# Mixture of eight experts: every expert over every token, or each token tile through its own expert

**Profiler page.** One profiled execution on the slowest core, in us unless ns is written; L12 is line 12 of the kernel. 1 busy time (PEld: TensorE's weight loads), 2 busy tenths in 40 slices (PEclk: granted clock), 3 DMA queues, 4 the chain that ended last, 5 costly groups with the idle time before them and its releaser, 6 DMA issues. The chain is left out here.

```text
span 2548.7 us, 42867 instructions
## 1 busy us (share of the span) xinstructions
PE 2154.3 (85%) x13567; PEld 1727.1 (68%) x13567; DVE 1590.7 (62%) x3654; ACT 1199.0 (47%) x3168; POOL 656.4 (26%) x749
## 2 busy tenths in 40 slices
PE   2689988999988868999889997999999876887876
PEld 1466666888866546666678886888888754655553
DVE  6688884544445668888464444666666653667653
ACT  1155553333325615556333333777777632556641
POOL 0133333101124513333301110000001132556641
PEclk6799999899988979999989998999999997989987
DMA  0000000211005100000021100000000001723301
GB/s 24 29 25 25 25 29 25 67 50 49 33 18 97 22 29 25 25 25 29 25 67 50 49 33 13 26 13 12 12 12 21 26 0 44 168 39 44 51 2 40
DMA packets 83699, 89.26 MB, mean 35 GB/s; under 512 B 10197, under 2 KB 62969, under 8 KB 83577
## 3 DMA queue, kind: packets, MB, share of 16 engines
q1 hardware_dynamic: 83576, 87.72, 13.9%
HBM read 69.34 MB, written 9.96 MB: 31 GB/s over the span
## 5 line engine op out<-in xcount | busy, mean ns | idle before, releaser
L897 POOL TENSOR_TENSOR prob<-prob,share 128x128 f32<-128x128 f32 (+3 forms) x256 | 184.7, 722 | 356.2 <-DVE share L942 355.7
L1428 DVE TENSOR_TENSOR prod<-gated,ps 128x512 f32<-128x512 f32 x128 | 87.9, 686 | 279.9 <-ACT gated L1349 278.6
L1723 ACT ACTIVATE prob<-ps,shift 128x256 f32<-128x256 f32 (+3 forms) x384 | 189.5, 501 | 152.0 <-DVE shift L1779 150.4
L1349 ACT ACTIVATE gated<-ps 128x512 f32<-128x512 f32 x128 | 76.7, 600 | 360.8 <-PE ps L38 360.8
L1890 PE MATMUL ps<-ident,prob 128*128 128x128 f32 x864 | 142.6, 296 | 75.5 <-ACT pt L1733 38.5
L36 PE MATMUL ps<-xt_hi,up_hi 128*128 128x512 f32 x512 | 205.4, 401 | 0.0
L37 PE MATMUL ps<-xt_hi,up_lo 128*128 128x512 f32 x512 | 205.0, 400 | 0.0
L38 PE MATMUL ps<-xt_lo,up_hi 128*128 128x512 f32 x512 | 204.8, 400 | 0.0
L999 ACT ACTIVATE pt_hi<-ps 128x128 fp32r<-128x128 f32 (+3 forms) x256 | 112.6, 440 | 188.7 <-PE ps L1054 188.7
L1779 DVE TENSOR_REDUCE shift<-ps 128x2 f32<-128x512 f32 (+2 forms) x192 | 144.5, 753 | 65.0 <-PE ps L1878 64.7
L1043 PE MATMUL ps<-kt,qt 128*128 (+4 forms) x512 | 182.3, 439 | 0.0
(11 more groups left out here) (389 smaller groups left out, 6231.6 us busy)
## 6 DMA issues: line engine op xcount, KB each, us to landing
raw<-in_L_ffn_w SPq DMA_DIRECT2D x48, 512.0 KB, 4.0
qp<-packs SPq DMA_DIRECT2D x48, 256.0 KB, 8.6
packs<-nat SPq DMA_DIRECT2D x16, 512.0 KB, 12.4
at<-in_L_ffn_wq SPq DMA_DIRECT2D x32, 128.0 KB, 2.2
vg_hi<-v_hi SPq DMA_DIRECT2D x16, 256.0 KB, 2.7
vg_lo<-v_lo SPq DMA_DIRECT2D x16, 256.0 KB, 2.9
kp<-packs SPq DMA_DIRECT2D x32, 128.0 KB, 4.0
late<-in_L_ffn_wo SPq DMA_DIRECT2D x2, 1536.0 KB, 6.7
```

The lines of the kernel that those rows point to most:

```text
L897: nc.gpsimd.tensor_tensor(prob[:, d, 0:keys(n)], prob[:, d, 0:keys(n)], share[:, d, :].to_broadcast([P, keys(n)]), ALU.mult).then_inc(p_no ...
L1723: last = A(prob[:, n % RING, e, 0:width], ps[:, SB + 2 * (n % 2) + e, 0:width], ACT.Exp, bias=shift[:, n % RING, e:e + 1], accum_out=total ...
```

**Old kernel.**

- time, median of 3: 2545.56 us (2543.56 to 2546.81)
- the profiled execution: 2550.45 us, its span 2548.7 us
- TensorE busy: 2154.3 us (85%)
- VectorE busy: 1590.7 us (62%)
- ScalarE busy: 1199.0 us (47%)
- GpSimd busy: 656.4 us (26%)
- mean granted TensorE clock: 0.924
- DMA: 89.26 MB, mean 35 GB/s

**Reference program.**

```python
def rmsnorm(x, w):
    var = jnp.mean(jnp.square(x), axis=-1, keepdims=True)
    return x * jax.lax.rsqrt(var + EPS) * w
...
logits = xt @ gate_w                      # xt 1024x256, gate_w 256x8
topv, topi = jax.lax.top_k(logits, 2)
probs = jax.nn.softmax(topv, axis=-1)
w = jnp.zeros_like(logits)
for kk in range(2):
    w = w + jax.nn.one_hot(topi[:, kk], 8) * probs[:, kk:kk + 1]
for e in range(8):
    h = jax.nn.silu(xt @ w1[e]) * (xt @ w3[e])   # w1, w3 256x512
    out = out + w[:, e:e + 1] * (h @ w2[e])      # w2 512x256
```

**Patch.** The first layer fills a DRAM buffer `slots` of 23 tiles of 128 rows with zeros. `experts` now does the normalisation itself, with the loads of all eight experts' weights issued in it, and keeps the normalised rows. It ranks every token within its two experts (triangular and all-ones matmuls), gives each expert whole tiles, and writes each row to its two slots in DRAM by 16 indirect transfers of 128 rows. Each of the 23 tiles is read back, transposed, split, taken through the expert that owns it (its number is read from SBUF into a register of each engine), and stored to DRAM. The weights are split once per tile. At the end 16 indirect transfers gather the rows, and two operations per token tile weight and add them. `x` and `u` are added on GpSimd.

```diff
+        SLOTS = (2 * TOK - EXPERTS) // P * P + EXPERTS * P
+        self.slots = nc.dram_tensor("slots", (SLOTS, D), F32, kind="Internal").ap()
+        self.back = nc.dram_tensor("back", (SLOTS, D), F32, kind="Internal").ap()
...
+            nc.gpsimd.memset(blank[:, :], 0.0).then_inc(blank_ready, 1)
+        @block.sync
+        def _(sp):
+            sp.wait_ge(blank_ready, 1)
+            sp.dma_start(core.slots.rearrange("(t p) d -> p t d", p=P),
+                         blank[:, :].unsqueeze(1).to_broadcast([P, core.slots.shape[0] // P, D])).then_inc(blanked, 16)
+            sp.wait_ge(blanked, 16)
...
+    TILES = (K * TOK - E) // P + E
+    LINES = DC * F
+    UP, HT, XT, DOWN, RANK, COUNT = 0, 2, 3, 4, 5, 6
+    slots_d, back_d = core.slots, core.back
...
+        raw = st.sb("raw", [P, E, 2, LINES])
+        raw2 = st.sb("raw2", [P, E, FC * D])
+        up_hi = st.sb("up_hi", [P, 2, 2, LINES], F32R)
+        up_lo = st.sb("up_lo", [P, 2, 2, LINES], F32R)
+        dn_hi = st.sb("dn_hi", [P, 2, FC * D], F32R)
+        dn_lo = st.sb("dn_lo", [P, 2, FC * D], F32R)
+        xs = st.sb("xs", [P, 3, D])
+        prod = st.sb("prod", [P, 2, F])
...
+        def load(sp):
+            sp.dma_start(gate[:, :, :], gate_d.rearrange("(c p) e -> p c e", p=P)).then_inc(gate_in, 16)
+            sp.dma_start(wrow[:, :], norm2_d.rearrange("(a n) -> a n", a=1).to_broadcast([P, D])).then_inc(wrow_in, 16)
+            for e in range(E):
+                for i, d in enumerate((w1_d, w3_d)):
+                    sp.dma_start(raw[:, e, i, :].rearrange("p (c f) -> p c f", c=DC),
+                                 d[e].rearrange("(c p) f -> p c f", p=P)).then_inc(weights_in[e], 16)
+                sp.dma_start(raw2[:, e, :].rearrange("p (c d) -> p c d", c=FC),
+                             w2_d[e].rearrange("(c p) d -> p c d", p=P)).then_inc(weights_in[e], 16)
+        normalise(core, u, "rms", 1e-5, weight_dram=norm2_d, ahead=load, rows_in=rows)
...
+            def fetch(k):
+                if k == 0:
+                    sp.wait_ge(scattered, 16 * K * NT)
+                if k >= 3:
+                    sp.wait_ge(xs_turned, k - 2)
+                sp.dma_start(xs[:, k % 3, :], slots_d[k * P:(k + 1) * P, :]).then_inc(xs_in[k % 3], 16)
+            for k in range(3):
+                fetch(k)
+            for k in range(TILES):
+                if k + 3 < TILES:
+                    fetch(k + 3)
+                sp.wait_ge(y_ready, k + 1)
+                sp.dma_start(back_d[k * P:(k + 1) * P, :], y[k % 2]).then_inc(y_stored[k % 2], 16)
...
+            pool.wait_ge(wrow_in, 16)
+            G.tensor_tensor(rows[:, :, :], rows[:, :, :], wrow[:, :].unsqueeze(1).to_broadcast([P, NT, D]),
+                            ALU.mult).then_inc(rows_ready, 1)
+            G.tensor_tensor(x[:, :, :], x[:, :, :], u[:, :, :], ALU.add).then_inc(residual_added, 1)
+            def split_down(k):
+                pool.wait_ge(weights_in[min(k, E - 1)], 48)
+                if k >= 2:
+                    pool.wait_ge(down_done, k - 1)
+                e = pool.value_load(owner[0:1, k:k + 1], min_val=0, max_val=E - 1)
+                src = raw2[:, bass.ds(e, 1), :].rearrange("p a n -> p (a n)")
+                G.tensor_copy(dn_hi[:, k % 2, :], src).then_inc(dn_hi_ready, 1)
+                pool.wait_ge(dn_hi_ready, k + 1)
+                G.tensor_tensor(dn_lo[:, k % 2, :], src, dn_hi[:, k % 2, :].bitcast(F32),
+                                ALU.subtract).then_inc(dn_ready, 1)
+            pool.wait_ge(rows_ready, 1)
+            pool.wait_ge(slots_ready, 1)
+            for t in range(NT):
+                for k in range(K):
+                    j = k * NT + t
+                    G.indirect_dma_start(slots_d[:, :], bass.IndirectOffsetOnAxis(ap=slot_of[:, j:j + 1], axis=0),
+                                         rows[:, t, :], None).then_inc(scattered, 16)
+            for k in range(TILES):
+                split_down(k)
+            for z in range(2):
+                pool.wait_ge(y_stored[z], 16 * ((TILES - z + 1) // 2))
+            for t in range(NT):
+                for k in range(K):
+                    j = k * NT + t
+                    G.indirect_dma_start(back[j], None, back_d[:, :],
+                                         bass.IndirectOffsetOnAxis(ap=slot_of[:, j:j + 1], axis=0)).then_inc(back_in[t], 16)
...
+            def split_up(k, i):
+                if i == 0:
+                    act.wait_ge(weights_in[min(k, E - 1)], 48)
+                    if k >= 2:
+                        act.wait_ge(up_done, k - 1)
+                e = 0 if k == 0 else act.value_load(owner[0:1, k:k + 1], min_val=0, max_val=E - 1)
+                src = raw[:, bass.ds(e, 1), i, :].rearrange("p a n -> p (a n)") if k else raw[:, 0, i, :]
+                A(up_hi[:, k % 2, i, :], src, ACT.Identity).then_inc(up_hi_ready, 1)
...
+            rows_hi(0)
+            for k in range(TILES + 2):
+                if k >= 2:
+                    result(k - 2)
+                if 1 <= k <= TILES:
+                    hidden_hi(k - 1)
+                if k + 1 < TILES:
+                    split_up(k + 1, 0)
+                if k < TILES:
+                    silu(k)
+                if k + 1 < TILES:
+                    split_up(k + 1, 1)
+                    rows_hi(k + 1)
...
+            dve.wait_ge(ranks_done, 1)
+            V.tensor_tensor(over[:, :, :], ps[:, COUNT, 0:E].unsqueeze(2).to_broadcast([P, E, NT - 1]),
+                            steps[:, :].unsqueeze(1).to_broadcast([P, E, NT - 1]), ALU.is_gt)
             settle(dve)
             V.tensor_tensor(pk[:, 3, :], pk[:, 1, :], pk[:, 2, :], ALU.mult)
+            V.reduce_sum(tiles[:, :], over[:, :, :], axis=AX)
+            settle(dve)
+            V.scalar_tensor_tensor(ahead_[:, :, :], tiles[:, :].unsqueeze(1).to_broadcast([P, E, E]), 1.0, under[:, :, :],
+                                   ALU.add, ALU.mult)
+            settle(dve)
+            V.reduce_sum(base[:, :], ahead_[:, :, :], axis=AX)
+            settle(dve)
+            V.tensor_tensor(started[:, :, :], order[:, :].unsqueeze(2).to_broadcast([P, TILES, E - 1]),
+                            base[:, 1:E].unsqueeze(1).to_broadcast([P, TILES, E - 1]), ALU.is_ge)
+            V.scalar_tensor_tensor(place[:, :, :], base[:, :].unsqueeze(1).to_broadcast([P, NT, E]), float(P),
+                                   ps[:, RANK, 0:NT * E].rearrange("p (t e) -> p t e", t=NT), ALU.mult, ALU.add)
+            settle(dve)
+            V.reduce_sum(owner_f[:, :], started[:, :, :], axis=AX)
+            V.tensor_tensor(chosen[:, :, :, :], mask[:, :, :, :], place[:, :, :].unsqueeze(1).to_broadcast([P, K, NT, E]), ALU.mult)
+            settle(dve)
+            V.reduce_sum(where_[:, :], chosen[:, :, :, :].rearrange("p k t e -> p (k t) e"), axis=AX)
+            V.tensor_copy(owner[:, :], owner_f[:, :]).then_inc(owner_ready, 1)
+            settle(dve)
+            V.tensor_copy(slot_of[:, :], where_[:, :]).then_inc(slots_ready, 1)
...
+            rows_lo(0)
+            for k in range(TILES + 1):
+                if k >= 1:
+                    hidden_lo(k - 1)
+                if k + 1 < TILES:
+                    split_up(k + 1, 0)
+                if k < TILES:
+                    product(k)
+                if k + 1 < TILES:
+                    rows_lo(k + 1)
+                    split_up(k + 1, 1)
+            dve.wait_ge(residual_added, 1)
+            for t in range(NT + 1):
+                if t < NT:
+                    dve.wait_ge(back_in[t], 32)
+                    V.scalar_tensor_tensor(x[:, t, :], back[t], pk[:, 2, t:t + 1], x[:, t, :], ALU.mult, ALU.add)
...
+            def rise(k):
+                pe.wait_ge(xs_ready, k + 1)
+                for i in range(2):
+                    pe.wait_ge(up_ready, 2 * k + i + 1)
+                    if k >= 1:
+                        if i == 0:
+                            pe.wait_ge(silu_done, k)
+                        else:
+                            pe.wait_ge(prod_ready, k)
+                    for c in range(DC):
+                        w = [part[:, k % 2, i, c * F:(c + 1) * F] for part in (up_hi, up_lo)]
+                        toks = slice(c * P, (c + 1) * P)
+                        last = mm3(nc, ps[:, UP + i, :], (xs_hi[k % 2][:, toks], xs_lo[k % 2][:, toks]), w,
+                                   start=c == 0, stop=c == DC - 1)
+                    last.then_inc(up_done if i else gate_done, 1)
+            def turn_hidden(k):
+                pe.wait_ge(prod_ready, k + 1)
+                if k >= 1:
+                    pe.wait_ge(h_ready, k)
+                for f in range(FC):
+                    last = T.transpose(ps[:, HT, f * P:(f + 1) * P], prod[:, k % 2, f * P:(f + 1) * P], core.ident[:, :])
+                last.then_inc(h_turned, 1)
+            def fall(k):
+                pe.wait_ge(h_ready, k + 1)
+                pe.wait_ge(dn_ready, k + 1)
```

(179 more changed lines are left out.)

119 lines of the change are left out of this document (47 added, 72 removed).

**Estimate beforehand.** It took TensorE to bound the expert layer, which runs twice. Tiles 150, routing, fill and drain 24, and transfers 46 gave 220 us, 48 less a layer, 96 in all: 2450 us; predicted 2455, range 2395 to 2540.

**Effect.** The kernel now needs 4.5% less time.

The changed kernel takes 2430.52 us (median of 4, 2426.97 to 2434.26) against 2546.18 us of the kernel before (median of 4, 2543.56 to 2547.21), measured together: 115.7 us less, a ratio of 0.9547 (95% interval 0.9527 to 0.9568).

A forecast was written before the change was run, and what follows sets the result against it.

The forecast's parts named there:

- A tile takes 6.5 us: Expert layer's tile loop: each of 23 tiles, with weights split per tile, was taken at 6.5 us, 150 us a layer.
- The floor put under it: TensorE's work in one tile: matmuls of one round, 4.1 us, plus six transposes of about 0.2 us, 5.3 us.
- Register reads and hand-offs could make a tile 9 us: Tile loop: register reads and hand-offs between engines make a tile 9 us, 207 us a layer.
- the strongest way to the other side: Tiles of 9 us and serialised indirect transfers of 70 us: 301 us a layer, 2612 us in all; slower had chance 0.14.
- The weights are asked for early, so nothing is charged: Expert weight loads: 12.6 MB take 98 us, with some 50 us of lead over the first tile; charged nothing.
- Indirect transfers, 46 us a layer: 16 scatters and 16 gathers per expert layer: 70 us if one after another, estimated at 46 with partial overlap.
- Routing 10, filling 5, draining 9 us: Around the tile loop: ranks, offsets and slots 10 us, first tile's fetch and fill 5, last tile's drain and store 9.
- The zeroing of the slots hides in the first layer: Kernel's first layer: zeroing the slots there was taken to be hidden, with no time added.
- The layer before takes 268 us: Expert layer of the kernel before, counted to its last additions: about 268 us, with 64 rounds of 4.1 us.

The follow-up runs named there:

- run 64: The changed kernel with its tile loop run 64 times instead of 23, everything ahead of and behind the loop kept: 2920.25 us (a single run).

**Why the prediction was right, and where its terms were off.**

It forecast 2455 us, 91 less, and 115.7 less were measured. The direction and the main cause hold: each token goes through two experts, so 23 tiles replace 64 rounds, and the loop from the first to the last product fell from 261.4 to 129.4 us in the first of the two layers and from 261.6 to 130.2 in the second. This is the main cause of the outcome: with the changed kernel's tile loop run 64 times instead of 23, and everything else left as it was, the time was 2920.25 us, 378 over the kernel before. So all else in the change together costs time, and the tiles left out, about 6 us each, pay for it.

- *A tile takes 6.5 us.* This term was too large: a tile took 5.88, which is 14 us a layer less. The floor put under it, 5.3 us for matmuls and transposes, was near: with GpSimd's split of the down weights left out after two tiles the kernel took 2385.36 us, and a tile 5.05 us with TensorE busy for 109.9 of 110 us. The other 0.83 us of a tile come from VectorE and GpSimd working on their splits at the same time, as they go when GpSimd's part is left out. The forecast had TensorE, VectorE, GpSimd and ScalarE busy for 5.3, 5.1, 4.9 and 4.6 us of a tile; in the loop it was 5.0, 4.6, 4.0 and 3.7, so the engines were less level than it said. VectorE's subtraction for 1024 columns of the up weights took 1.58 us where two 512-wide ones of 0.80 were forecast, and that agreement is luck. Both are means of unlike cases: before, the median of the 32 in the first expert layer was 0.68 us and the longest took 2.84; after, one took about 1.22 us alone and 1.6 to 2.4 us, once 2.68, beside a GpSimd operation. The Trainium skill, SBUF — State Buffer, section "SBUF: two separate sides", says that a VectorE operation with two SBUF inputs and a GpSimd operation that reads SBUF exclude each other at a shared port pair for a whole instruction. The trace agrees: a subtraction of VectorE that started at 590.14 us, while one of GpSimd ran until 591.48, ended 1.08 us after it, one that started at 596.41 ended 1.09 us after GpSimd's, and GpSimd's took 3.28 us when VectorE's was already running.
- *Register reads and hand-offs could make a tile 9 us* (the strongest way to the other side). They did not. With the experts fixed when the program is built the kernel took 2410.91 us and a tile 5.61, so without the reads only 0.27 us were won, although a read delays VectorE's start behind ScalarE by about 0.7 us: VectorE's subtraction then met GpSimd's work more often and rose to 2.03 us. Nor did the indirect transfers come to 70 us.
- *The weights are asked for early, so nothing is charged.* This step failed. The estimate was about when they arrive: 98 us, though 24 loads of 4.0 us are 96, and 4.0 us was the time from issue to landing of one and not their spacing. They came at 372 GB/s, which is 34 us for 12.6 MB. What was missed is the issuing queue. After the first six its loads take about 1.4 us each to issue, the last until 470.4 us, and the barrier behind the normalisation, which the other engines reach at 450.8 us, waits for that queue too. All engines stood for 20 us a layer. With the loads moved behind the barrier, where the kernel before had issued its first ones too, the kernel took 2385.35 us, and the two layers 37.8 us less.
- *Indirect transfers, 46 us a layer.* The 32 took 40: GpSimd issues one every 1.27 us in the scatter and 1.26 in the gather, 20.3 and 19.9 us, with TensorE and ScalarE idle and VectorE busy for 2.1 and 5.6 us, so all of it is on the path. The 2.2 us of a plain 128 KB transfer is the latency of one, not the spacing. The Trainium skill, DMA: Bandwidth & Descriptors, section "Anatomy of one DMA — SWDGE (gpsimd) path", gives about 2.0 us plus the bytes at 436 GB/s for a transfer issued by GpSimd, which is an estimate of 2.3 us for these 128 KB; the profile has 2.4 us from issue to landing for the scatter and 2.7 for the gather, close to it.
- *Routing 10, filling 5, draining 9 us.* From the logits' copy to the slots it took 7.0 us; from the end of the scatter to the first product 10.8, of which 2.13 us are VectorE's first wait booked as issue; from the last product to the first gather 7.2 us. The zeroing of the slots hides in the first layer, as forecast: that layer took 64.4 us after and 64.2 before.
- *The layer before takes 268 us.* From 469.5 to the last addition at 742.6 it is 273.

In sum the layer took 211 us from the moment at which the first SiLU came before, where 220 was forecast. From the first to the last product the loop took 129 us against a term of 150, and the transfers 40 against 46; routing, filling and draining with their short waits came to 26 us and not 24. Against that stand about 16 us that the sum had nowhere: 12 until the logits are ready, which are that late because of the 20 us at the barrier, and 3 to 4 of last additions. So errors of both signs met, and that the total came so near is in part luck. Each layer gained 62 us where 48 were forecast, and about 10 us were lost again in the seventh layer, at a lower granted clock.

**What to carry to other kernels.**

Leaving out work pays only by what each piece left costs in its new form: here a tile went from 4.1 to 5.88 us. 0.83 us of that went when GpSimd's weight split was left out; at the 5.05 us that remained TensorE was busy throughout, and what it has more than in a round of 4.1 us is six transposes. The part of the layer outside the tiles grew from 42 to 107 us (304 less 64 times 4.1, 242 less 23 times 5.88); by an estimate from these numbers the two forms would meet at about 33 tiles. A queue that issues large loads ahead of a barrier holds everybody at it; put the loads behind it, or only as many ahead as the queue takes quickly (here the first six of 512 KB took 0.6 us each to issue, the others 1.4). A wait booked on another engine may hold a register read of one's own: compare the releaser's end with the start.

**What the runs showed of the hardware.**

- A VectorE subtraction of 128x1024 (both inputs in SBUF) took 1.21 us alone and 2.42 beside GpSimd's subtraction; GpSimd's took 2.3 to 2.4 us when it was first and 3.28 when VectorE was. Started at different points of GpSimd's operation (590.14 and 596.41 us), VectorE's ended 1.08 and 1.09 us after it.
- Behind a semaphore, a read of an expert's number from SBUF into a register, with the address worked out from it, put the next VectorE operation 0.76 us after the releaser's end; without it 0.03 us.
- An indirect transfer of 128 rows of 1 KB occupies GpSimd for 0.96 us and comes every 1.27 us, also while the DMA engines move 387 GB/s.
- Weight loads in a row reached 372 GB/s; in the kernel before, one of 512 KB took 4.0 us from issue to landing.
- The granted TensorE clock was 0.50 in the scatter's stretch and 0.51 in the gather's, in which TensorE did nothing, and 1.00 in the loop between.
